# Arrays in PSUM for the selection of granules in a graph attention kernel

## The chip, the cores and the metric

The kernel runs on 1 core of one Trainium2 chip. The metric is the device time of one execution in microseconds (us), as a median over runs. Engines are named as in the profile: PE multiplies and transposes, DVE is the vector engine, ACT the scalar engine, POOL the GpSimd engine, SP the engine that only starts transfers here. SBUF is the working memory of 128 partitions, PSUM the smaller memory that PE writes its results to; DVE and ACT read and write both.

## What is computed

A graph attention network of two layers over 12500 service nodes and 200000 edges (plus a loop per node), and a dense layer on rows of its result.

```python
def gat_conv(x, src, dst, W, att_src, att_dst, bias, heads):
    h = (x @ W).reshape(N, heads, Fout)
    a_s = jnp.einsum('nhc,hc->nh', h, att_src)
    a_d = jnp.einsum('nhc,hc->nh', h, att_dst)
    e = jax.nn.leaky_relu(a_s[src] + a_d[dst], NEG_SLOPE)
    m = jax.ops.segment_max(e, dst, num_segments=N)
    ex = jnp.exp(e - m[dst])
    alpha = ex / (jax.ops.segment_sum(ex, dst, num_segments=N)[dst] + 1e-16)
    out = jax.ops.segment_sum(h[src] * alpha[:, :, None], dst, num_segments=N)
    return out.reshape(N, heads * Fout) + bias

g = gat_conv(service_emb, src, dst, W1, att_src1, att_dst1, b1, heads=2)
g = gat_conv(jax.nn.elu(g), src, dst, W2, att_src2, att_dst2, b2, heads=1)
x = jnp.concatenate([user_emb[user_idx], g[context_idx].reshape(2048, -1)], axis=1)
return x @ fc_w + fc_b          # 2048 x 256 by 256 x 12500
```

Only nodes that `context_idx` asks for need the second layer.

## The kernel before

The kernel has four stages. `weights_and_sort` sorts the edges, packed into integer keys of destination, a flag and source, over 128 partitions by 2048 columns (until some 457 us). `sum_messages` then runs twice, once for each attention layer. `finish_nodes` divides the sums, and `dense_layer` makes the final product.

In layer 1 the sorted edges form 26 groups of 64 tiles of 128 edges. For each group POOL starts 63 indirect transfers (L1379), each of which gathers 128 rows of the node table; the 64th tile is fetched row by row by SP (L1411). Rows lie in two halves of `fetched`, for even and odd groups. POOL begins on a group once the semaphore `summed` says that the group two before it is done: it starts out with two groups' credit, so groups 0 and 1 need not wait, and group 2 waits for the products of group 0. PE transposes the scores of a group once its rows have landed (L1435). DVE makes attention weights from them (L1528 to L1593), builds a one-hot matrix for each tile (L1620) and adds PE's product of it and the rows (L1456) into the accumulator (L1602). From group 3 on, finished nodes are converted between the tiles (`node_updates`).

Ahead of group 0, while POOL already gathers, the function `meanwhile` of `sum_messages` has two tasks for DVE. `index_tiles` (L630 to L660) makes row numbers and places for all tiles, with PE's transposes of them in the four PSUM arrays `ps_free`, the same that later take the sums. `choose_granules` (L904 to L1020) then finds the groups of four edges (granules) that lead to an asked node, for layer 2. It works on arrays of 128 x 2048, cut out of the space of the accumulator by `wide(n)`. They are, in order: three fields of the keys (L904 to L906); `asks`, `loops` and `others` (L908 to L910); two running sums along the columns, `state` and `until` (L915, L916); some short operations on one partition (L919 to L940); the row number of each edge (L943, L944, L947); `need`, `code` and the maximum over a granule (L949 to L951); packed keys (L953, L955), which ACT stores to memory; a running sum over granules (L956); then two one-hot matrices of 34 x 128 columns (L982), their difference (L986), and PE's and ACT's ranking of the granules (L884, L897). At the end it clears the accumulator (L1981). All DVE work stands in program order, so group 0's work on DVE begins only behind it.

DVE instructions count a semaphore up as they end; `mine.settle()` waits for all up to there. ACT converts `node` and `edge` from integers to floats (L889, L890) once DVE has signalled `fields_ready`, and DVE waits for that (`converted`) ahead of L943.

Of the kernel before, what the change touches and what calls it, by code (L numbers as in the profile page):

```python
# [83 lines left out]
SLOTS = 4  # L84
# [473 lines left out]
def index_tiles(nc, dram, keep, m, scratch, ps_free, rows_now, rows_copied):  # L558
# [45 lines left out]
    def tensor(pe):  # L604
        for n, (lo, hi) in enumerate(parts):
            pe.wait_ge(rows_ready, n + 1)
            for b in range(lo, hi):
# [3 lines left out]
                to = ps_free[b % 2]  # L611
                nc.tensor.transpose(to[:, 0:P], row[:, b, :], keep["ident"][:, :])
                nc.tensor.transpose(to[0:1, P:2 * P], node[:, b, 1:2], keep["ident"][:, :])
                nc.tensor.transpose(ps_free[2 + b % 2][:, 0:P], loop[:, b, :], keep["ident"][:, :]).then_inc(rows_turned, 1)

    def scalar(act):
        for b in range(BLOCKS):
            act.wait_ge(rows_turned, b + 1)
            nc.scalar.copy(keep["places"][:, b * P:(b + 1) * P], ps_free[2 + b % 2][:, 0:P]).then_inc(places_out, 1)
        act.wait_ge(places_out, BLOCKS)  # L620

    def vector(dve):
        v = nc.vector
        mine = Steps(dve, step)
        for n, (lo, hi) in enumerate(parts):
# [27 lines left out]
            for b in range(lo, hi):  # L653
                dve.wait_ge(rows_turned, b + 1)
                of, cols = ps_free[b % 2], slice(b * P, (b + 1) * P)
# [5 lines left out]
        dve.wait_ge(rows_out, BLOCKS)  # L661

# [121 lines left out]
def choose_granules(nc, dram, keep, m, scratch, ps_free, marked, clear):  # L784
# [14 lines left out]
    edges, nodes, asks, loops, others, state = (wide(n) for n in range(4, 10))  # L799
    until, need, own_row, row = wide(10), wide(11), wide(0), wide(4, I32)  # L800
# [15 lines left out]
    lane_wide = m.sbuf("lane_wide", [P, P])  # L816
# [49 lines left out]
    def tensor(pe):  # L866
# [14 lines left out]
        for n in range(SHIFTS):  # L881
            if n >= SLOTS:
                pe.wait_ge(ranked, n - SLOTS + 1)
            nc.tensor.matmul(ps_free[n % SLOTS][:, :], above[:, n, :], centred[:, :], start=True, stop=True  # L884
                             ).then_inc(spread, 1)

    def scalar(act):
        act.wait_ge(fields_ready, 1)
        nc.scalar.copy(nodes, node).then_inc(converted, 1)  # L889
        nc.scalar.copy(edges, edge).then_inc(converted, 1)  # L890
        store_packed(act)
        act.wait_ge(bounds_ready, 1)
        for n in range(SHIFTS):
# [3 lines left out]
            nc.scalar.activation(spare[:, n % 2, :], ps_free[n % SLOTS][:, :], ACT.Sign, bias=bounds[:, 0, n:n + 1], scale=-1.0,  # L897
                                 accum_out=counts[:, n:n + 1]).then_inc(ranked, 1)

    def vector(dve):  # L900
        v = nc.vector
        mine = Steps(dve, step)
        dve.wait_ge(keys_in, 16)
# [12 lines left out]
        mine.did(v.tensor_tensor_scan(until, asks, asks, 0.0, ALU.add, ALU.max))  # L916
# [44 lines left out]
        mine.did(v.tensor_scalar(lane_wide[:, :], keep["lane"][:, :], float(PER_TILE), None, ALU.mult))  # L961
        dve.wait_ge(totals_ready, 1)
# [1069 lines left out]
```

## Time and profile before

| what | value |
|---|---|
| median of 3 runs | 3446.54 us (3445.03 to 3447.77) |
| the profiled execution | 3446.13 us, span 3444.3 us |
| PE busy | 2001.0 us (58%) |
| DVE busy | 2563.7 us (74%) |
| ACT busy | 160.4 us (5%) |
| POOL busy | 1866.8 us (54%), of it 1707.9 us in the gathers of L1379 |

The span runs from the first to the last instruction of the profiled execution. Busy time is an average over stages: until some 457 us DVE sorts, from 469 to about 2800 us the two attention layers run with POOL's gathers under way almost all the time, and after that PE and the stores of the results fill the dense layer. In a timeline row stand the start and the duration in us, the engine, the line, the operation, its output and inputs by the program's names, its shape, and in brackets how long the engine was idle before it and what ended that. `graph_acc` is the accumulator, of which the arrays of `wide` are parts.

### The profile page before, as it was taken

To read this page: it belongs to the slowest core of one execution; us is meant where nothing else is said; L and a number is where in the kernel's file an instruction comes from. 1 tells how busy PE (TensorE), PEld (TensorE's weight loads), DVE (VectorE), ACT (ScalarE), POOL (GpSimd) and SP (SyncE) were. 2 spreads that over 40 slices of the span, in tenths; PEclk is the share of its full clock that TensorE was granted. 3 is DMA by queue.
4 is the path that set the end of the run, shared out by engine and by line. 5 is a ranking of instruction groups with operands and counts; after the bars stand their busy time and mean duration, and the time that the engine had idled before them with its cause. 6 is when DMAs were issued, how large, how long until landed. Compare 5 with 4: busy or idle time off the path is not lost. (4 is left out here: it accounts for less than half of the span.)

```text
span 3444.3 us, 45457 instructions
## 1 busy us (share of the span) xinstructions
PE 2001.0 (58%) x8007; PEld 1183.2 (34%) x8008; DVE 2563.7 (74%) x6024; ACT 160.4 (5%) x434; POOL 1866.8 (54%) x1934
## 2 busy tenths in 40 slices
PE   1221113665666655566666666555565246999999
PEld 1211101222232222223232322222233124888887
DVE  9999987777788877777887788777777355555554
ACT  0000002000000000000000000000000000100000
POOL 1410047777777777777777777777772753300000
PEclk6555555887888877778787788777787567999999
DMA  2100021111112111111111111111110116845544
GB/s 95 41 0 0 0 59 37 30 30 30 31 32 33 31 31 31 31 31 31 31 31 31 31 33 31 32 31 31 31 23 9 28 22 181 228 202 239 232 185 194
DMA packets 114074, 212.14 MB, mean 62 GB/s; under 512 B 67270, under 2 KB 70458, under 8 KB 101238
## 3 DMA queue, kind: packets, MB, share of 16 engines
q0 software_dynamic: 61184, 64.57, 12.7%
q1 hardware_dynamic: 38496, 123.94, 9.3%
q10 hardware_dynamic: 14096, 20.85, 1.8%
q14 instruction: 256, 2.10, 0.2%
q8 instruction: 42, 0.69, 0.1%
HBM read 94.66 MB, written 113.17 MB: 60 GB/s over the span
## 5 line engine op out<-in xcount | busy, mean ns | idle before, releaser
L1379 POOL DMA_INDIRECT layer_fetched<-table,layer_rows_now x1766 | 1707.9, 967 | 608.4 <-issue 535.4
L1456 PE MATMUL layer_ps_sum<-layer_onehot,layer_fetched 128*65 128x256 f32 (+1 forms) x3584 | 1171.0, 433 | 331.5 <-DVE layer_onehot L1620 265.6
L1620 DVE SCALAR_TENSOR_TENSOR layer_onehot<-layer_ps_weights,layer_places_now,layer_weights_now 128x256 f32<-128x256 f32 (+1 forms) x1792 | 821.4, 461 | 35.1 <-issue 34.0
L1456 PEld LDWEIGHTS layer_ps_sum<-layer_onehot,layer_fetched 128*65 128x65 f32 x3584 | 430.2, 152 | 950.6 <-DVE layer_onehot L1620 904.5
L1602 DVE TENSOR_TENSOR graph_acc<-graph_acc,layer_ps_sum 65x256 f32 (+1 forms) x1792 | 711.8, 397 | 48.6 <-PE layer_ps_sum L1456 30.3
L1851 DVE TENSOR_TENSOR dense_results<-dense_ps,dense_fc_b 128x500 f32<-128x500 f32 x400 | 271.3, 678 | 251.1 <-PE dense_ps L1906 251.1
L1906 PE MATMUL dense_ps<-dense_w_high,dense_x_low 128*128 128x500 f32 x800 | 312.4, 390 | 0.0
L1906 PE MATMUL dense_ps<-dense_w_high,dense_x_high 128*128 128x500 f32 x800 | 311.6, 390 | 0.0
L1906 PE MATMUL dense_ps<-dense_w_low,dense_x_high 128*128 128x500 f32 x800 | 311.5, 389 | 0.0
L1435 PE MATMUL layer_ps_scores<-all_ident,layer_fetched 128*64 128x128 f32 (+1 forms) x112 | 29.5, 413 | 314.4 <-DMA layer_fetched<-table,layer_rows_now 314.4
L1532 DVE TENSOR_TENSOR layer_own_loop<-layer_ps_scores,graph_marks 64x256 f32<-64x256 f32 (+1 forms) x30 | 11.9, 398 | 222.2 <-PE layer_ps_scores L1435 222.2
L1906 PEld LDWEIGHTS dense_ps<-dense_w_low,dense_x_high 128*128 128x128 f32 x800 | 150.9, 189 | 30.8
L1906 PEld LDWEIGHTS dense_ps<-dense_w_high,dense_x_high 128*128 128x128 f32 x800 | 150.8, 189 | 30.3
L1906 PEld LDWEIGHTS dense_ps<-dense_w_high,dense_x_low 128*128 128x128 f32 x800 | 150.7, 188 | 30.7 <-DVE dense_x_low L1838 0.2
L390 PE MATMUL sort_turned<-all_ident,sort_key_a 128*128 128x128 f32 x112 | 25.0, 416 | 222.5 <-DVE sort_key_a L532 222.5
L854 POOL IOTA layer_wanted<- 128x34 f32 x1 | 0.2, 178 | 267.9 <-POOLq L133 267.9
L1435 PEld LDWEIGHTS layer_ps_scores<-all_ident,layer_fetched 128*64 128x64 f32 (+1 forms) x112 | 14.8, 158 | 328.4 <-issue 326.5
L293 POOL DMA_INDIRECT all_ranks<-rank_of,sort_idx x48 | 54.3, 1131 | 126.8 <-DMA rank_of<-sort_rank 112.5
L1449 PE MATMUL layer_ps_weights<-all_ident,layer_z 64*128 64x64 f32 (+1 forms) x56 | 12.7, 321 | 167.5 <-ACT layer_z L1487 167.5
L1617 DVE TENSOR_TENSOR graph_acc<-graph_acc,layer_ps_small 65x2 f32 (+1 forms) x30 | 4.6, 154 | 129.7 <-issue 129.7
L390 PEld LDWEIGHTS sort_turned<-all_ident,sort_key_a 128*128 128x128 f32 x112 | 22.7, 225 | 224.7 <-DVE sort_key_a L532 224.7
L1120 DVE RECIPROCAL graph_nodes_now<-graph_nodes_now 128x512 f32<-128x512 f32 x24 | 80.5, 3353 | 0.8
(326 smaller groups left out, 1886.7 us busy)
## 6 DMA issues: line engine op xcount, KB each, us to landing
out<-dense_results SPq DMA_DIRECT2D x80, 1250.0 KB, 4.4
layer_fetched<-table SPq DMA_DIRECT2D x3328, 0.3 KB
layer_fetched<-table,layer_rows_now POOLq DMA_INDIRECT x1766, 2.5
dense_raw<-in_L_rec_fc_w ACTq DMA_DIRECT2D x4, 2500.0 KB, 12.8
dense_fc_b<-in_L_rec_fc_b ACTq DMA_DIRECT2D x5, 1250.0 KB, 13.1
table<-sort_table SPq DMA_DIRECT2D x1, 3369.1 KB
sort_nodes<-in_L_rec_service_emb SPq DMA_DIRECT2D x1, 3125.0 KB
sort_table<-in_L_rec_service_emb SPq DMA_DIRECT2D x1, 3125.0 KB
```

Source lines behind the costliest of these rows:

```text
L293: nc.gpsimd.indirect_dma_start(keep["ranks"][:, c:c + 1], None, dram["rank_of"], bass.IndirectOffsetOnAxis(ap=idx[:, c:c + 1], axis=0)).th ...
L390: last = nc.tensor.transpose(out, inp, ident[:, :])
L1120: nc.vector.reciprocal(nodes[:, 0, 0:blocks * P], nodes[:, 0, 0:blocks * P]).then_inc(inverted, 1)
L1379: nc.gpsimd.indirect_dma_start(fetched[:, r, :], None, table, bass.IndirectOffsetOnAxis(ap=rows_now[:, r:r + 1], axis=0)).then_inc(landed[ ...
L1435: t = nc.tensor.transpose(ps_scores[:, c, :], fetched[:, tiles, LOADS + c], ident[:, :])
L1449: nc.tensor.transpose(turned_weights[:, h, :], weight[:, h, :], ident[0:rows, 0:rows])
L1456: nc.tensor.matmul(ps_sum[r % SLOTS][0:LOADS, 0:heads * P], fetched[:, half * rows + r, 0:LOADS], onehot[:, r % SLOTS].rearrange("p h c -> ...
L1532: mine.did(v.tensor_tensor(own_loop[:, :, :], ps_scores[:, heads:both, :], marks[:, 2, at_marks, :].to_broadcast([rows, heads, P]), ALU.add))
L1602: v.tensor_tensor(to, to, ps_sum[q % SLOTS][0:LOADS, 0:heads * P].rearrange("p (h c) -> p h c", h=heads), ALU.add).then_inc(added, 1)
L1620: v.scalar_tensor_tensor(out=onehot[:, r % SLOTS, :, :], in0=lane_close.unsqueeze(1).to_broadcast([P, heads, P]), scalar=places_now[:, r:r ...
L1851: v.tensor_tensor(results[:, t % ring, piece(s)], ps[s][:, 0:cols], fc_b[:, slot, piece(s)], ALU.add).then_inc(biased, 1)
L1906: q = nc.tensor.matmul(ps[s][:, 0:cols], a[:, k, own], b[:, slot, k, piece(s)], start=(n == 0), stop=(n == len(terms) - 1))
```

## The change

The four PSUM arrays `ps_sum` become one of 4 x 512 columns, `ps_sums`, and `choose_granules` uses it as one array of 2048 columns. `asks`, `nodes` and `need` stand in it, one after the other. The second input of the running sum `until` becomes a column of zeros that is read again and again. The row number is made by two operations in place of three: `nodes` is overwritten in PSUM, and the second one writes integers at once. ACT converts the node numbers after the scans, in four pieces, since the array holds `asks` until then. The multiples of 32 for the one-hots, `lane_wide`, move to the PSUM array `ps_node`, and are made behind the wait for PE's totals. DVE waits at the end of indexing for ACT's last copy out of the PSUM arrays.

```diff
@@ choose_granules: arrays
-    edges, nodes, asks, loops, others, state = (wide(n) for n in range(4, 10))
-    until, need, own_row, row = wide(10), wide(11), wide(0), wide(4, I32)
+    in_psum = ps_free[:, :, :].rearrange("p s c -> p (s c)")
+    asks = nodes = need = in_psum
+    edges, loops, others, state = wide(4), wide(7), wide(8), wide(9)
+    until, own_row, row = wide(10), wide(11), wide(0, I32)
...
-    lane_wide = m.sbuf("lane_wide", [P, P])
+    zero = m.sbuf("zero", [P, 1])
+    zeros = zero[:, 0:1].to_broadcast([P, COLS])
+    lane_wide = keep["ps_node"][:, 384:384 + P]
@@ choose_granules: scalar
         act.wait_ge(fields_ready, 1)
-        nc.scalar.copy(nodes, node).then_inc(converted, 1)
         nc.scalar.copy(edges, edge).then_inc(converted, 1)
+        act.wait_ge(scanned, 1)
+        for s in range(SLOTS):
+            nc.scalar.copy(ps_free[:, s, :], node[:, s * 512:(s + 1) * 512]).then_inc(converted, 1)
         store_packed(act)
@@ choose_granules: vector
         mine = Steps(dve, step)
+        mine.did(v.memset(zero[:, :], 0.0))
         dve.wait_ge(keys_in, 16)
...
-        mine.did(v.tensor_tensor_scan(until, asks, asks, 0.0, ALU.add, ALU.max))
+        mine.did(v.tensor_tensor_scan(until, asks, zeros, 0.0, ALU.add, ALU.max))
...
-        dve.wait_ge(converted, 2)
-        mine.then(v.scalar_tensor_tensor(out=own_row, in0=nodes, scalar=1.0, in1=loops, op0=ALU.add, op1=ALU.mult))
-        mine.then(v.scalar_tensor_tensor(out=own_row, in0=edges, scalar=-1.0, in1=own_row, op0=ALU.add, op1=ALU.add))
+        dve.wait_ge(converted, 1 + SLOTS)
+        mine.then(v.scalar_tensor_tensor(out=nodes, in0=nodes, scalar=1.0, in1=loops, op0=ALU.add, op1=ALU.mult))
         dve.wait_ge(turned, 2)
         mine.did(v.tensor_copy(few[:, 1:2], ps_limit))
-        mine.then(v.tensor_copy(row, own_row))
+        mine.then(v.scalar_tensor_tensor(out=row, in0=edges, scalar=-1.0, in1=nodes, op0=ALU.add, op1=ALU.add))
...
-        mine.did(v.tensor_scalar(lane_wide[:, :], keep["lane"][:, :], float(PER_TILE), None, ALU.mult))
         dve.wait_ge(totals_ready, 1)
+        mine.did(v.tensor_scalar(lane_wide, keep["lane"][:, :], float(PER_TILE), None, ALU.mult))
         mine.then(v.tensor_copy(few[:, 2:4], ps_totals))
@@ index_tiles: vector
         dve.wait_ge(rows_out, BLOCKS)
+        dve.wait_ge(places_out, BLOCKS)
@@ sum_messages
-        ps_sum = [m.psum(f"ps_sum{s}", [P, 512]) for s in range(SLOTS)]
+        ps_sums = m.psum("ps_sums", [P, SLOTS, 512])
+        ps_sum = [ps_sums[:, s, :] for s in range(SLOTS)]
```

What stands in a row on DVE from the fields of the keys to the two scans, before (a scan is listed as SCALAR_TENSOR_TENSOR here; lines are those of the kernel before):

```order
L904 TENSOR_SCALAR graph_acc<-graph_acc 128x2048
L905 TENSOR_SCALAR graph_acc<-graph_acc 128x2048
L906 TENSOR_SCALAR graph_acc<-graph_acc 128x2048
L908 TENSOR_SCALAR graph_acc<-graph_acc 128x2048
L909 TENSOR_SCALAR graph_acc<-graph_acc 128x2048
L910 TENSOR_SCALAR graph_acc<-graph_acc 128x2048
L915 SCALAR_TENSOR_TENSOR graph_acc<-graph_acc 128x2048
L916 SCALAR_TENSOR_TENSOR graph_acc<-graph_acc 128x2048
```

The same place in the changed kernel, whose lines are some 8 further on:

```order
L910 MEMSET layer_zero 128x1
L912 TENSOR_SCALAR graph_acc<-graph_acc 128x2048
L913 TENSOR_SCALAR graph_acc<-graph_acc 128x2048
L914 TENSOR_SCALAR graph_acc<-graph_acc 128x2048
L916 TENSOR_SCALAR layer_ps_sums<-graph_acc 128x2048
L917 TENSOR_SCALAR graph_acc<-graph_acc 128x2048
L918 TENSOR_SCALAR graph_acc<-graph_acc 128x2048
L923 SCALAR_TENSOR_TENSOR graph_acc<-graph_acc,layer_ps_sums 128x2048
L924 SCALAR_TENSOR_TENSOR graph_acc<-layer_ps_sums,layer_zero 128x2048
```

The memset of `zero` is new; `asks` goes to `layer_ps_sums` (L916, before L908), and each scan has one input there or in the column of zeros.

DVE from the row numbers to the maximum over granules, before:

```order
L943 SCALAR_TENSOR_TENSOR graph_acc<-graph_acc 128x2048
L944 SCALAR_TENSOR_TENSOR graph_acc<-graph_acc 128x2048
L946 COPY layer_few<-graph_ps_node 128x1
L947 CAST graph_acc<-graph_acc 128x2048
L949 TENSOR_SCALAR graph_acc<-graph_acc,layer_few 128x2048
L950 SCALAR_TENSOR_TENSOR graph_acc<-graph_acc 128x2048
L951 TENSOR_REDUCE graph_nodes_now<-graph_acc 128x512
```

And now:

```order
L951 SCALAR_TENSOR_TENSOR layer_ps_sums<-layer_ps_sums,graph_acc 128x2048
L953 COPY layer_few<-graph_ps_node 128x1
L954 SCALAR_TENSOR_TENSOR graph_acc<-graph_acc,layer_ps_sums 128x2048
L956 TENSOR_SCALAR layer_ps_sums<-graph_acc,layer_few 128x2048
L957 SCALAR_TENSOR_TENSOR graph_acc<-graph_acc,layer_ps_sums 128x2048
L958 TENSOR_REDUCE graph_nodes_now<-layer_ps_sums 128x512
```

The conversion L947 is gone, the copy of `few` lies between the two remaining steps of the row numbers, and `need` goes to PSUM.

ACT from the copies of places to the ranking of granules, before:

```order
L619 COPY graph_places<-layer_ps_sum 128x128 x13
L889 CAST graph_acc<-graph_acc 128x2048
L890 CAST graph_acc<-graph_acc 128x2048
L851 DMA granules<-graph_acc 128x2048
L897 ACTIVATE graph_nodes_now,layer_counts<-layer_ps_sum,layer_bounds 128x512 x34
```

The same stretch of ACT in the changed kernel:

```order
L619 COPY graph_places<-layer_ps_sums 128x128 x13
L894 CAST graph_acc<-graph_acc 128x2048
L897 CAST layer_ps_sums<-graph_acc 128x512 x4
L856 DMA granules<-graph_acc 128x2048
L904 ACTIVATE graph_nodes_now,layer_counts<-layer_ps_sums,layer_bounds 128x512 x34
```

The conversion of 2048 columns of node numbers became four of 512 into `layer_ps_sums`, behind the edges' one.

## Rows read from the trace of the kernel before

**Rows 1.** POOL's waits, 480 to 2540 us: total us, times, longest us.
```profile
POOL layer_fetched L1379 <- issue: 491.8, 1613, 0.3
POOL layer_fetched L1379 <- PE layer_ps_sum L1456: 2.1, 7, 0.3
```

**Rows 2.** L1379 by stretch: us, POOL busy us (gathers), PE clock, DMA share.
```profile
494.10:546.35 52.25, 46.17 (x20) 0.53 0.21 46
501.30:524.10 22.80, 20.27 (x8) 0.50 0.08 14
533.90:543.80 9.90, 9.27 (x2) 0.50 0.08 15
599.10:649.00 49.90, 37.72 (x40) 0.93 0.18 30
```

**Rows 3.** POOL timeline: start us, duration us, operation [idle before].
```profile
494.13 2.32 POOL L1379 DMA_INDIRECT layer_fetched<-table,layer_rows_now  x1 [0.30 <-issue]
...
501.43 4.91 POOL L1379 DMA_INDIRECT layer_fetched<-table,layer_rows_now  x1 [0.30 <-issue]
...
539.33 4.30 POOL L1379 DMA_INDIRECT layer_fetched<-table,layer_rows_now  x1 [0.30 <-issue]
...
659.10 0.95 POOL L1379 DMA_INDIRECT layer_fetched<-table,layer_rows_now  x1 [0.30 <-issue]
```

**Rows 4.** DVE timeline, selection of granules; columns as in rows 3.
```profile
497.51 1.23 DVE L908 TENSOR_SCALAR graph_acc<-graph_acc 128x2048 f32<-128x2048 int32 x1
...
501.16 4.42 DVE L915 TENSOR_TENSOR_SCAN graph_acc<-graph_acc 128x2048 f32<-128x2048 f32 x1 [0.15 <-DVE graph_acc L910]
505.50 4.40 DVE L916 TENSOR_TENSOR_SCAN graph_acc<-graph_acc 128x2048 f32<-128x2048 f32 x1
...
513.36 2.29 DVE L943 SCALAR_TENSOR_TENSOR graph_acc<-graph_acc 128x2048 f32<-128x2048 f32 x1
...
518.09 1.22 DVE L947 CAST graph_acc<-graph_acc 128x2048 int32<-128x2048 f32 x1
...
532.10 0.16 DVE L963 COPY layer_few<-graph_ps_node 128x2 f32<-128x2 f32 x1 [0.80 <-PE graph_ps_node L875]
...
533.53 9.28 DVE L982 SCALAR_TENSOR_TENSOR graph_acc<-layer_lane_wide,layer_bounds 128x4352 bf16<-128x4352 f32 x2
...
582.95 0.42 DVE L1532 TENSOR_TENSOR layer_own_loop<-layer_ps_scores,graph_marks 64x256 f32<-64x256 f32 x1 [4.79 <-PE layer_ps_scores L1435]
```

**Rows 5.** DVE groups, 597 to 647 us: count, busy us, mean ns, idle before.
```profile
L1620 DVE SCALAR_TENSOR_TENSOR layer_onehot<-layer_ps_weights,layer_places_now,layer_weights_now 128x256 f32<-128x256 f32 x64 | 29.8, 469 | 1.7 <-issue 1.7
```

**Rows 6.** PE timeline, group 0 of layer 1.
```profile
581.76 1.04 PE L1435 MATMUL layer_ps_scores<-all_ident,layer_fetched 128*64 128x128 f32 x4 [13.49 <-DMA layer_fetched<-table,layer_rows_now]
...
623.55 23.34 PE L1456 MATMUL layer_ps_sum<-layer_onehot,layer_fetched 128*65 128x256 f32 x64 [1.84 <-DVE layer_onehot L1620]
```

**Rows 7.** DVE by stretch: L904 to L906, L909 and L910, L953 to L960, L986.
```profile
493.90:497.50 3.60, 3.54 (x4) 0.92 1.12 183
...
542.80:545.30 2.50, 2.44 (x2) 0.50 0.10 15
sum 14.40, DVE 13.86; mean DVE 3.46
```

**Rows 8.** DVE timeline: operations with PSUM on one side, and L1132 without.
```profile
576.73 0.29 DVE L1513 COPY layer_ps_weights<-all_lane 128x128 f32<-128x128 f32 x1
...
845.04 0.68 DVE L1117 TENSOR_SCALAR graph_nodes_now<-graph_ps_node 128x512 f32<-128x512 f32 x1
...
862.91 0.47 DVE L1132 TENSOR_SCALAR graph_nodes_now<-graph_nodes_now,all_b 128x512 f32<-128x512 f32 x1
```

**Rows 9.** ACT timeline: 512 columns read from PSUM.
```profile
547.44 0.69 ACT L897 ACTIVATE graph_nodes_now<-layer_ps_sum,layer_bounds 128x512 bf16<-128x512 f32 x1 [42.59 <-DVEq L993]
```

**Rows 10.** DVE and POOL timelines at the start of layer 1.
```profile
467.62 0.29 DVE L657 CAST layer_rows_now<-layer_ps_sum 128x128 int32<-128x128 f32 x1 [1.13 <-PE layer_ps_sum L614]
...
468.78 1.31 POOL L1379 DMA_INDIRECT layer_fetched<-table,layer_rows_now  x1 [7.34 <-DVE layer_rows_now L657]
```

More of the change, by code:

```diff
@@ L610, in tensor @@
                     pe.wait_ge(places_out, b - 1)
-                to = ps_free[b % 2]
+                to = ps_free[:, b % 2, :]
                 nc.tensor.transpose(to[:, 0:P], row[:, b, :], keep["ident"][:, :])
                 nc.tensor.transpose(to[0:1, P:2 * P], node[:, b, 1:2], keep["ident"][:, :])
-                nc.tensor.transpose(ps_free[2 + b % 2][:, 0:P], loop[:, b, :], keep["ident"][:, :]).then_inc(rows_turned, 1)
+                nc.tensor.transpose(ps_free[:, 2 + b % 2, 0:P], loop[:, b, :], keep["ident"][:, :]).then_inc(rows_turned, 1)
     def scalar(act):
@@ L618, in scalar @@
             act.wait_ge(rows_turned, b + 1)
-            nc.scalar.copy(keep["places"][:, b * P:(b + 1) * P], ps_free[2 + b % 2][:, 0:P]).then_inc(places_out, 1)
+            nc.scalar.copy(keep["places"][:, b * P:(b + 1) * P], ps_free[:, 2 + b % 2, 0:P]).then_inc(places_out, 1)
         act.wait_ge(places_out, BLOCKS)
@@ L654, in vector @@
                 dve.wait_ge(rows_turned, b + 1)
-                of, cols = ps_free[b % 2], slice(b * P, (b + 1) * P)
+                of, cols = ps_free[:, b % 2, :], slice(b * P, (b + 1) * P)
                 if b == 0:
@@ L883, in tensor @@
                 pe.wait_ge(ranked, n - SLOTS + 1)
-            nc.tensor.matmul(ps_free[n % SLOTS][:, :], above[:, n, :], centred[:, :], start=True, stop=True
+            nc.tensor.matmul(ps_free[:, n % SLOTS, :], above[:, n, :], centred[:, :], start=True, stop=True
                              ).then_inc(spread, 1)
@@ L896, in scalar @@
                 act.wait_ge(ranked, n - 1)
-            nc.scalar.activation(spare[:, n % 2, :], ps_free[n % SLOTS][:, :], ACT.Sign, bias=bounds[:, 0, n:n + 1], scale=-1.0,
+            nc.scalar.activation(spare[:, n % 2, :], ps_free[:, n % SLOTS, :], ACT.Sign, bias=bounds[:, 0, n:n + 1], scale=-1.0,
                                  accum_out=counts[:, n:n + 1]).then_inc(ranked, 1)
@@ L982, in vector @@
             mine.did(v.scalar_tensor_tensor(
-                out=to, in0=lane_wide[:, :].unsqueeze(1).to_broadcast([P, SHIFTS, P]), scalar=-1.0,
+                out=to, in0=lane_wide.unsqueeze(1).to_broadcast([P, SHIFTS, P]), scalar=-1.0,
                 in1=bounds[:, n, :].unsqueeze(2).to_broadcast([P, SHIFTS, P]), op0=ALU.add, op1=ALU.is_ge))
@@ L1328, in sum_messages @@
             sp_passed = m.sem("sp_passed")
-        meanwhile = meanwhile(m, ps_sum, rows_now, rows_copied, added) if meanwhile else {}
+        meanwhile = meanwhile(m, ps_sums, rows_now, rows_copied, added) if meanwhile else {}
         pairs = always // 2
```

## The prediction

> **What bounds the kernel now.** I read the POOL waits first. In layer 1 POOL issues 26 groups of 63 row gathers (L1379), and between 480 and 2540 us it waits for hardly anything: 1613 gathers come after the usual pause of 0.3 us, and the 7 noted as released by a matmul waited no longer, 0.3 us at most [rows 1]. So POOL's string of gathers, at 0.94 + 0.30 = 1.25 us each, sets the length of this stage, and DVE and PE wait for rows, not the other way round. A microsecond that one gather loses is lost to the whole kernel, as long as nothing else is late.
>
> Next, the length of a gather. From 599 to 649 us 40 gathers take 37.72 us, 0.943 each. From 494 to 546 us, while DVE selects granules, 20 gathers take 46.17 us [rows 2]. The excess is 46.17 - 20 x 0.943 = 27.3 us. Laying POOL beside DVE shows when it comes: the gather of 501.43 lasts 4.91 us and ends 0.76 us after the scan L915, which ran from 501.16 to 505.58; that of 539.33 spans the second half of L982 [rows 3, 4]. L915 and L982 each read two arrays from SBUF. The gather of 494.13 (2.32 us) lies under L904 and L905, which read one array and run at L908's pace, 1.23 us for 2048 columns, about twice as fast per column as L943's 2.29 [rows 3, 4]. In the calm stretch DVE is busy too, with L1620 above all, which reads one array from PSUM and one from SBUF [rows 5], and there gathers keep 0.943. So a gather stands still while DVE reads two arrays from SBUF or runs at the fast pace, and does not when one of two arrays lies in PSUM.
>
> The third thing to see is who comes next. DVE finishes selecting, makes two short scans and then idles 4.79 us before L1532, because PE's L1435 waits 13.49 us for group 0's gathers [rows 4, 6]. Group 0's products end at 623.55 + 23.34 = 646.89 us [rows 6]. Group 2's first gather, which overwrites group 0's rows and must wait for those products, starts at 659.10 us, straight after the gather before it [rows 3]. That wait is idle by 12.2 us now. It becomes the limit when POOL gets more than that.
>
> **The change, on POOL.** Of the 27.3 us, 8 gathers under L915 to L950 (20.27 us) and 2 under L982 (9.27 us) [rows 2] carry 29.54 - 10 x 0.943 = 20.1 us. Every long DVE operation in those two stretches now has its second array in PSUM, writes to PSUM, or is gone (the cast L947). The other 7.2 us lie under operations that stay as they are: L904 to L906, L909, L910, L953 to L956, L960, L986. Their phase against the gathers shifts. If each stopped a gather for its whole time, they would cost the 13.9 us for which DVE is busy with them [rows 7]. So POOL gets back between 27.3 - 13.9 = 13.4 and 27.3 us. I take 20.1, since the same operations cost 7.2 us in the trace. POOL would be ready for group 2 at 659.1 - 20.1 = 639.0 us (645.7 at the worst).
>
> **The change, on DVE.** Each item moves the end of the selection:
> - The memset of zero: one column, ahead of L904; 0.1 us, an estimate below the 0.16 us of the two-column L963 [rows 4].
> - L908 writes PSUM. L1117 and L1132 are one operation over 512 columns; it takes 0.68 us from PSUM and 0.47 us from SBUF [rows 8]. The fast pace is therefore lost; at L943's pace 2048 columns take 2.29 us in place of 1.23 [rows 4]: +1.06. A write of 2048 columns to PSUM is not in the trace; L1513 writes 128 in 0.29 us [rows 8]. Were the fast pace kept, the item would be 0.
> - L949 writes PSUM likewise, by the same step: +1.06, or 0.
> - Scans, L943, L944, L950, L951 and L982 run at one pace, L943's or slower; I take no change. L943 now reads and writes the same PSUM array. No row shows that; between 0 and, if reading and writing took turns, +2.3. I take 0, since L1620 keeps the plain pace with PSUM on one side [rows 5].
> - The cast L947 falls away, as L944 writes integers: 1.22 us [rows 4] and a gap of 0.04, -1.26.
> - The lane multiples now sit behind the wait at L963, whose 0.80 us of idle time covered them [rows 4]. Their cover is gone: 128 columns into PSUM are 0.29 us by L1513 [rows 8], some of it overlapped with the copy behind: +0.21.
> - ACT converts node numbers after the scans rather than before them, in four pieces. Their price is at most 0.69 us each, by L897's 512 columns [rows 9]: 2.8 us. Between the scans' end and L943 lie 513.36 - (505.50 + 4.40) = 3.5 us of small DVE work [rows 4], which hides them. At double price they would be 2.1 us late. Behind ACT only the store of packed keys is queued, due when DVE has made them, seven long operations later. The extra wait for ACT's last copy of places at the end of indexing costs nothing: ACT makes one copy of a block while DVE makes two.
>
> The sum is 0.10 + 1.06 + 1.06 - 1.26 + 0.21 = +1.2 us, between -0.9 (fast pace kept) and +5.6 (both doubts at their worst). Behind it DVE no longer waits for gathers: group 0's rows land some 20 us earlier, so L1532 follows the two scans at once. Group 0 moves by 1.2 - 4.8 = -3.6 us, and its products end at 643.3 us.
>
> **Where it meets.** POOL is ready at 639.0 us, the products at 643.3 us. POOL now waits. For its waking I take the first gather of all, at 468.78 us, 0.87 us after the copy it waited for (467.62 + 0.29) [rows 10]. Group 2 starts at 644.2 us instead of 659.1: **14.9 us earlier**. Some 5 us of what POOL saves is thus not cashed in. From there on POOL is the limit again: group 1's rows are there by 641 us, DVE starts it at about 648 and needs 64 us (582.95 to 646.89), so its products are done near 712, before POOL asks at 644.2 + 63 x 1.25 = 723 us. The later groups run at the old rhythm, and the rest is shifted whole. The profiled execution took 3446.1 us (span 3444.3), 0.4 below the median of the runs; minus 14.9 that gives **3431.2**, and 3431.6 from the median. I say 3431.4.
>
> **The rivals.**
> 1. *POOL isn't freed.* The gathers might stall for another reason than the second SBUF array, the sheer length of the operations say: L1620 takes only 0.47 us [rows 5]. Then DVE's +1.2 us goes into its 4.79 us of idle time and nothing changes: 3446. Against it: a stop would show even at 0.4 us, and 40 gathers average 0.943 [rows 2]. The Trainium skill (SBUF, "SBUF: two separate sides") has DVE and GpSimd share one pair of SBUF ports, taken by a DVE instruction with two SBUF inputs; by that rule, with which the gather of 501.43 agrees, this rival falls. Freed by half, POOL is ready at 649 and 10 us are gained.
> 2. *DVE gets faster as well.* If operations on two SBUF arrays were slowed by that, a PSUM array would halve L943, L944, L950 and L982: 3 x 1.15 + 4.6 = 8 us, group 0's products would end near 635, and POOL's own 639.0 would be the limit: 20.1 us, 3426. Against it: L1620, with one array in PSUM, takes 0.469 us for 256 columns [rows 5]; at half of L943's 1.12 ns a column it would be 0.14 us and a fixed cost larger than any small operation's here (L963: 0.16). The Trainium skill (Vector Engine (DVE) Microarchitecture Reference, "7. Points that are easy to get wrong") says that a scalar-tensor-tensor with two SBUF sources other than bf16 runs at half throughput; by it this rival would be the result; L1620 speaks against it.
> 3. *Slower.* One mechanism: DVE operations 2048 columns long run at half pace on PSUM. Those that touch PSUM now take 2.3 (L908) + 4.42 + 4.40 + 2.3 each for L943, L944, L949, L950 and L951 + 9.28 = 32 us, which would double. It decides once DVE is later by more than 4.8 + 659.1 - 646.9 - 0.9 = 16.1 us; at 32 + 1.2 group 2 would start 17 us later than now: 3463. For it: nothing longer than 512 columns touches PSUM in the rows. Against it: L1117's 512 columns take 0.68 us, no more than L943's pace and a fixed cost. If only the three writers doubled (+7), 8 us of gain would stay: 3438.
>
> **How the numbers follow.** Forecast (10 to 17 us gained): 0.80, with 17 from a DVE at -0.9 and 10 from one at +5.6 or a POOL freed by half. Rival 2: 0.04. Writers at half pace: 0.04. Rival 1: 0.08. Rival 3: 0.04. Measurements tell this kernel from no change at about 0.2%, 6.9 us. Faster: 0.80 + 0.04 + 0.04 = 0.88; same 0.08; slower 0.04. The range reaches from rival 2 to the writers at half pace, 3426 to 3438, and leaves out rivals 1 and 3.
>
> **What would show it.** In the changed kernel's profile the gathers from 501 to 524 us should take 0.94 us. PE's first L1435 should come near 570 us, right behind the selection's matmuls. DVE's idle time before L1532 should be gone, and L1532 start near 579.3. The 127th gather should show a wait of about 5 us for PE's sums and start near 644. L908 and L949 should take 2.3 to 2.4 us. The forecast is wrong if gathers under the long scans still last over 4 us, if that wait is missing, or if L1532 is later than 583 us.

## The result, and the profile of the changed kernel

| | before | after |
|---|---|---|
| median, measured side by side, 5 runs each | 3447.77 us (3445.03 to 3449.98) | 3432.30 us (3431.66 to 3433.11) |
| span of the profiled execution | 3444.3 us | 3431.3 us |
| POOL busy in the gathers | 1707.9 us | 1690.7 us |
| group 2's first gather | 659.10 us | 644.33 us |
| the 1512 gathers from there to the last of group 25 | 1894.7 us | 1897.3 us |

The ratio is 0.9958, with a 95% interval from 0.9946 to 0.9969: faster by 14.5 us (10.7 to 18.6); the two medians themselves lie 15.5 us apart. The prediction was 3431.4. Lines of the changed kernel stand 7 or 8 higher: the gathers are L1387 now.

POOL's gathers by stretch, as in [rows 2] (us, POOL busy us and gathers, clock, DMA share):

```profile
494.10:546.35 52.25, 41.10 (x37) 0.53 0.26 58
501.30:524.10 22.80, 17.32 (x19) 0.50 0.14 28
533.90:543.80 9.90, 7.46 (x9) 0.50 0.23 59
590.00:640.00 50.00, 36.92 (x40) 0.87 0.15 30
```

The stretch of the scans holds 19 gathers of 0.91 us (the first and the last are cut by its edges) instead of 8 of 2.5, that of the one-hots 9 instead of 2. POOL's waits, to set against [rows 1], and its timeline, against [rows 3]:

```profile
POOL layer_fetched L1387 <- issue: 494.5, 1622, 0.3
POOL layer_fetched L1387 <- PE layer_ps_sums L1464: 7.9, 9, 5.5
```

```profile
494.28 2.33 POOL L1387 DMA_INDIRECT layer_fetched<-table,layer_rows_now  x1 [0.30 <-issue]
496.91 1.53 POOL L1387 DMA_INDIRECT layer_fetched<-table,layer_rows_now  x1 [0.30 <-issue]
...
499.99 2.34 POOL L1387 DMA_INDIRECT layer_fetched<-table,layer_rows_now  x1 [0.30 <-issue]
502.64 0.94 POOL L1387 DMA_INDIRECT layer_fetched<-table,layer_rows_now  x1 [0.30 <-issue]
...
526.36 1.74 POOL L1387 DMA_INDIRECT layer_fetched<-table,layer_rows_now  x1 [0.30 <-issue]
528.40 2.42 POOL L1387 DMA_INDIRECT layer_fetched<-table,layer_rows_now  x1 [0.30 <-issue]
...
544.86 2.38 POOL L1387 DMA_INDIRECT layer_fetched<-table,layer_rows_now  x1 [0.30 <-issue]
...
637.87 0.94 POOL L1387 DMA_INDIRECT layer_fetched<-table,layer_rows_now  x1 [0.30 <-issue]
644.33 0.94 POOL L1387 DMA_INDIRECT layer_fetched<-table,layer_rows_now  x1 [5.51 <-PE layer_ps_sums L1464]
```

Six gathers are long between 490 and 550 us, all beside operations that the change left as they were. Their excess is 2.33 + 1.53 + 2.34 + 1.74 + 2.42 + 2.38 - 6 x 0.943 = 7.1 us, where it was 27.3. The last row is the new wait: POOL is done with group 1 at 638.8 us and needs PE's sums.

DVE's timeline, against [rows 4]:

```profile
497.66 2.29 DVE L916 TENSOR_SCALAR layer_ps_sums<-graph_acc 128x2048 f32<-128x2048 int32 x1
...
502.37 4.42 DVE L923 TENSOR_TENSOR_SCAN graph_acc<-graph_acc,layer_ps_sums 128x2048 f32<-128x2048 f32 x1 [0.15 <-DVE graph_acc L918]
506.71 4.40 DVE L924 TENSOR_TENSOR_SCAN graph_acc<-layer_ps_sums,layer_zero 128x2048 f32<-128x2048 f32 x1
...
514.36 2.30 DVE L951 SCALAR_TENSOR_TENSOR layer_ps_sums<-layer_ps_sums,graph_acc 128x2048 f32<-128x2048 f32 x1
...
516.77 2.28 DVE L954 SCALAR_TENSOR_TENSOR graph_acc<-graph_acc,layer_ps_sums 128x2048 int32<-128x2048 f32 x1
519.09 2.41 DVE L956 TENSOR_SCALAR layer_ps_sums<-graph_acc,layer_few 128x2048 f32<-128x2048 f32 x1
...
532.91 0.29 DVE L969 TENSOR_SCALAR graph_ps_node<-all_lane 128x128 f32<-128x128 f32 x1 [1.09 <-PE graph_ps_node L880]
...
534.69 9.28 DVE L989 SCALAR_TENSOR_TENSOR graph_acc<-graph_ps_node,layer_bounds 128x4352 bf16<-128x4352 f32 x2
...
579.28 0.39 DVE L1540 TENSOR_TENSOR layer_own_loop<-layer_ps_scores,graph_marks 64x256 f32<-64x256 f32 x1
```

The scans and one-hots take what they took (4.42, 4.40, 9.28); only the writers into PSUM are longer. The idle 4.79 us ahead of `own_loop` (L1532 before, L1540 now) are gone. PE's timeline, against [rows 6], and ACT's conversion of node numbers:

```profile
569.25 1.06 PE L1443 MATMUL layer_ps_scores<-all_ident,layer_fetched 128*64 128x128 f32 x4
...
624.70 18.72 PE L1464 MATMUL layer_ps_sums<-layer_onehot,layer_fetched 128*65 128x256 f32 x52 [0.21 <-DVE layer_onehot L1628]
```

```profile
511.19 2.14 ACT L897 CAST layer_ps_sums<-graph_acc 128x512 f32<-128x512 int32 x4 [6.93 <-DVEq L926]
```

PE turned group 0's scores 9 us before DVE asked for them, and finished group 0's products at 643.42 us, 0.91 us before POOL's waking. ACT ended at 513.33 us, 1.0 us ahead of L951.

### The profile page after: what moved, and what is told of

Its sections match the earlier page's. It is cut to its first block and busy times, and to the rows that moved or that the text cites. A ratio compares the mean times of both kernels' runs of the same rounds, so it can differ in the third digit from the quotient of the medians.

```text
span 3431.3 us, 45460 instructions
## 1 busy us (share of the span) xinstructions
PE 2003.4 (58%) x8007; PEld 1186.3 (35%) x8008; DVE 2565.4 (75%) x6024; ACT 160.9 (5%) x437; POOL 1850.4 (54%) x1934
## 5 line engine op out<-in xcount | busy, mean ns | idle before, releaser
L1387 POOL DMA_INDIRECT layer_fetched<-table,layer_rows_now x1766 | 1690.7, 957 | 612.4 <-issue 535.0
L1464 PE MATMUL layer_ps_sums<-layer_onehot,layer_fetched 128*65 128x256 f32 (+1 forms) x3584 | 1174.4, 435 | 328.9 <-DVE layer_onehot L1628 264.5
L1464 PEld LDWEIGHTS layer_ps_sums<-layer_onehot,layer_fetched 128*65 128x65 f32 x3584 | 434.2, 152 | 947.8 <-DVE layer_onehot L1628 899.8
L1610 DVE TENSOR_TENSOR graph_acc<-graph_acc,layer_ps_sums 65x256 f32 (+1 forms) x1792 | 715.8, 399 | 48.2 <-PE layer_ps_sums L1464 30.0
L1443 PE MATMUL layer_ps_scores<-all_ident,layer_fetched 128*64 128x128 f32 (+1 forms) x112 | 29.0, 408 | 288.1 <-DMA layer_fetched<-table,layer_rows_now 288.1
L1540 DVE TENSOR_TENSOR layer_own_loop<-layer_ps_scores,graph_marks 64x256 f32<-64x256 f32 (+1 forms) x30 | 11.9, 396 | 207.4 <-PE layer_ps_scores L1443 207.4
L1443 PEld LDWEIGHTS layer_ps_scores<-all_ident,layer_fetched 128*64 128x64 f32 (+1 forms) x112 | 14.9, 157 | 301.4 <-issue 299.4
(326 smaller groups left out, 1887.4 us busy)
## 6 DMA issues: line engine op xcount, KB each, us to landing
dense_fc_b<-in_L_rec_fc_b ACTq DMA_DIRECT2D x5, 1250.0 KB, 13.3
```

The source lines that it names most:

```text
L1387: nc.gpsimd.indirect_dma_start(fetched[:, r, :], None, table, bass.IndirectOffsetOnAxis(ap=rows_now[:, r:r + 1], axis=0)).then_inc(landed[ ...
L1443: t = nc.tensor.transpose(ps_scores[:, c, :], fetched[:, tiles, LOADS + c], ident[:, :])
L1464: nc.tensor.matmul(ps_sum[r % SLOTS][0:LOADS, 0:heads * P], fetched[:, half * rows + r, 0:LOADS], onehot[:, r % SLOTS].rearrange("p h c -> ...
L1540: mine.did(v.tensor_tensor(own_loop[:, :, :], ps_scores[:, heads:both, :], marks[:, 2, at_marks, :].to_broadcast([rows, heads, P]), ALU.add))
L1610: v.tensor_tensor(to, to, ps_sum[q % SLOTS][0:LOADS, 0:heads * P].rearrange("p (h c) -> p h c", h=heads), ALU.add).then_inc(added, 1)
```

## The experiments

Theory: gathers stand still under DVE's operations on two SBUF arrays; freed of that, POOL is ready some 20 us earlier; group 0's chain on DVE and PE lets it use 14.9 of them; and what group 2's start gains, the run gains. Rivals: one part alone does all of it; POOL's start does not carry to the end. For each run three numbers are read from the trace: the time from the first gather (which starts between 468.8 and 472.7 us) to group 2's first, the time of the 1512 later gathers (from the start of the first to the start of the last), and how many of these last over 1.05 us, with their excess over 0.944. The kernel before had medians of 3451.5, 3448.9, 3448.6 and 3448.4 us in the four later sessions; each ratio is to the one beside it.

The three numbers belong to the one execution that was profiled, median and ratio to 5 to 11 executions. The two need not agree: the profiled execution of e_onehots was the fastest of its 11 (3438.95 us), that of e_rows_need the slowest (3454.28).

| kernel | to group 2, us | 1512 later gathers, us | long ones: count, excess us | median us | ratio to before (95%) |
|---|---|---|---|---|---|
| before, first profile | 190.32 | 1894.66 | 22, 7.3 | | |
| after, first profile | 175.38 | 1897.28 | 32, 9.7 | 3432.30 | 0.9958 (0.9946 to 0.9969) |
| e_scans | 182.46 | 1900.26 | 32, 12.8 | 3449.04 | 0.9991 (0.9982 to 1.0000) |
| e_onehots | 182.19 | 1894.74 | 19, 6.5 | 3446.20 | 0.9983 (0.9974 to 0.9992) |
| e_rows_need | 184.13 | 1903.54 | 27, 11.9 | 3449.89 | 0.9994 (0.9985 to 1.0003) |
| e_late_before | 190.20 | 1904.23 | 34, 13.0 | 3456.00 | 1.0014 (1.0005 to 1.0023) |
| after_again | 175.32 | 1894.06 | 18, 5.7 | 3434.30 | 0.9960 (0.9947 to 0.9974) |
| e_late_after | 179.41 | 1901.71 | 37, 14.0 | 3443.84 | 0.9981 (0.9972 to 0.9990) |
| e_best | 171.46 | 1901.10 | 33, 13.3 | 3434.11 | 0.9957 (0.9944 to 0.9971) |
| before_again | 190.32 | 1895.69 | 24, 7.9 | 3448.16 | 0.9998 (0.9989 to 1.0007) |
| e_calm_before | 190.69 | 1891.22 | 3, 0.5 | 3442.00 | 0.9980 (0.9971 to 0.9989) |
| e_calm_after | 175.29 | 1888.57 | 3, 0.5 | 3426.23 | 0.9935 (0.9922 to 0.9949) |
| e_calm_best | 171.54 | 1888.75 | 4, 0.6 | 3421.77 | 0.9921 (0.9907 to 0.9934) |
| e_calm_late_before | 189.97 | 1888.45 | 6, 0.9 | 3441.47 | 0.9980 (0.9971 to 0.9989) |

### One part of the change at a time

**e_scans**: the kernel before, with `asks` in PSUM and the column of zeros. Like e_rows_need below, it also has the change's one PSUM array `ps_sums` and its wait at the end of indexing; code that is left out is marked by dots.

```diff
-    edges, nodes, asks, loops, others, state = (wide(n) for n in range(4, 10))
+    in_psum = ps_free[:, :, :].rearrange("p s c -> p (s c)")
+    asks = in_psum
+    edges, nodes, loops, others, state = (wide(n) for n in (4, 5, 7, 8, 9))
...
-        mine.did(v.tensor_tensor_scan(until, asks, asks, 0.0, ALU.add, ALU.max))
+        mine.did(v.tensor_tensor_scan(until, asks, zeros, 0.0, ALU.add, ALU.max))
```

> The kernel before with only the asked elements in PSUM (and zeros as the second input of the sum `until`); row numbers, needs and lane multiples stay in SBUF. Theory (a gather of POOL stands still while DVE reads two arrays from SBUF, and POOL is the limit until DVE's chain catches it): the gathers under the two scans fall from 4.9 and 4.0 us to 0.94, the others stay, so POOL gains 3.97 + 3.07 = 7.0 us (7.5 with what L908's slower write frees). DVE's chain is 1.2 us later and is not the limit. Time: 7 us below the kernel before, some 3440. Rival A (the gathers stall by the length of DVE's operations, and something else made the whole change faster): no gain here, 3447. Rival B (each part brings its share of the 15 us that the whole change brings, since POOL is freed less than the rows say): 7.0 / 20.1 x 15 = 5 us.

**e_onehots**: the kernel before, with the lane multiples alone in PSUM.

```diff
-    lane_wide = m.sbuf("lane_wide", [P, P])
+    lane_wide = keep["ps_node"][:, 384:384 + P]
...
-        mine.did(v.tensor_scalar(lane_wide[:, :], keep["lane"][:, :], float(PER_TILE), None, ALU.mult))
         dve.wait_ge(totals_ready, 1)
+        mine.did(v.tensor_scalar(lane_wide, keep["lane"][:, :], float(PER_TILE), None, ALU.mult))
```

> The kernel before with only the lane multiples in PSUM, so that the two one-hot operations (L982) read one array from SBUF. Theory: the two gathers under them fall from 4.97 and 4.30 us to 0.94, POOL gains 7.4 us, DVE's chain is 0.2 us later and not the limit: 7.4 us below the kernel before, some 3440. Rival A (length of the operations): 0. Rival B (shares of 15 us): 5.5 us.

**e_rows_need**: the kernel before, with `nodes` and `need` alone in PSUM, and the row number in two steps.

```diff
+    in_psum = ps_free[:, :, :].rearrange("p s c -> p (s c)")
+    asks, nodes = wide(6), in_psum
+    need = in_psum
...
-        mine.then(v.tensor_copy(row, own_row))
+        mine.then(v.scalar_tensor_tensor(out=row, in0=edges, scalar=-1.0, in1=nodes, op0=ALU.add, op1=ALU.add))
```

> The kernel before with only node numbers and needs in PSUM (and the row numbers in two operations); asked elements and lane multiples stay in SBUF. Theory: the four gathers under L943 to L950 lose 2.06 + 1.71 + 0.83 + 1.09 = 5.7 us less, DVE's chain is 0.2 us shorter: 5.7 us below the kernel before, some 3441. With the two other parts alone the sum is then 7.0 + 7.4 + 5.7 = 20.1 us, against 15 for all three at once. Rival A: 0. Rival B: 4.2 us.

The gathers by stretch, columns as above, in e_scans, in e_onehots and in e_rows_need:

```profile
501.30:524.10 22.80, 18.53 (x15) 0.50 0.16 28
533.90:543.80 9.90, 8.68 (x5) 0.50 0.35 121
```

```profile
501.30:524.10 22.80, 20.06 (x10) 0.50 0.09 14
533.90:543.80 9.90, 7.46 (x9) 0.50 0.37 100
```

```profile
501.30:524.10 22.80, 19.35 (x12) 0.50 0.12 20
533.90:543.80 9.90, 8.99 (x4) 0.50 0.26 86
```

Each part frees the gathers beside its own operations: moving 128 lane multiples into PSUM alone restores the nine gathers of the one-hots' stretch. (These stretches are cut at fixed times, and each kernel's operations shift a little against them.) At group 2's start the parts give 7.9, 8.1 and 6.2 us, 22.2 together, against 20.2 by which POOL is ready earlier in the whole change; there 14.9 arrive, because the wait for PE's sums takes the rest. So no part does all of it, and the shares of rival B (5, 5.5 and 4.2 us) are too small for these starts.

In time the three forecasts (7.0, 7.4 and 5.7 us) missed: the medians fell by 2.5, 5.3 and 1.6 us, and the interval of e_rows_need includes no change at all. These times alone would not refute rival B. In the profiles, the later gathers of e_scans and e_rows_need took 5.6 and 8.9 us longer than those of the kernel before. Those of e_onehots did not (0.1 us longer), and that execution was 7.2 us shorter than the first profiled one of the kernel before; its median fell by less.

### Lengthening DVE's chain

One more clearing of 65x4096 behind the last one; it repeats work and changes no value.

```diff
         clear(dve, 7 * COLS, last)
+        dve.wait_ge(added, SLOTS)
+        mine.then(v.memset(scratch[0:LOADS, 0:4096], 0.0))
```

> The kernel before with one more clearing of 65 x 4096 columns on DVE behind the last clearing of the selection, 4.3 us by the pace of the clearings there (14336 columns in 14.9 us). Clearings stall no gather in the trace. Theory: DVE's 4.79 us of idle time ahead of group 0's scores takes them up: within 0.5 us of the kernel before. Rival (DVE's chain, not POOL's gathers, sets the start of group 0 there): 4.3 us slower.

> The changed kernel with one more clearing of 65 x 4096 columns on DVE behind the last clearing of the selection, 4.3 us. Theory (in the changed kernel POOL waits for group 0's products, which stand at the end of DVE's chain): all of it is paid, 4.3 us slower than the changed kernel, and POOL's wait ahead of group 2 grows from 5.5 to 9.8 us. Rival (POOL's gathers, or something later, are still the limit): no change.

DVE's timeline of e_late_before, and POOL's of e_late_after:

```profile
576.72 3.47 DVE L1008 MEMSET graph_acc<- 65x4096 f32 x1 [0.92 <-DVE graph_acc L1983]
...
583.57 0.39 DVE L1534 TENSOR_TENSOR layer_own_loop<-layer_ps_scores,graph_marks 64x256 f32<-64x256 f32 x1
```

```profile
650.53 0.94 POOL L1389 DMA_INDIRECT layer_fetched<-table,layer_rows_now  x1 [9.97 <-PE layer_ps_sums L1466]
```

In the changed kernel DVE's chain is the limit: the clearing moves group 2's start by 4.1 us and lengthens POOL's wait from 5.5 to 10.0 us. In the kernel before the idle time ahead of `own_loop` takes it up, and group 2 starts as ever (190.20 against 190.32). Yet that run was 4.5 us longer, and e_late_after 9.5 us longer than after_again beside it, more than the 4.1. Both have later gathers that stall more (13.0 and 14.0 us of excess). So both forecasts held at group 2's start and missed in time: the step from there to the end was wrong.

### A shorter chain

**e_best**: the changed kernel; ACT clears 6144 of the accumulator's columns, and DVE's last clearing waits for PE's spreading matmuls alone instead of ACT's whole ranking.

```diff
@@ scalar, behind the node numbers
+        act.wait_ge(converted, 1 + SLOTS)
+        nc.scalar.copy(scratch[0:LOADS, COLS:4 * COLS], zero[0:LOADS, 0:1].to_broadcast([LOADS, 3 * COLS])
+                       ).then_inc(added, 1)
@@ vector
-        last = 7 * COLS + SHIFTS * P
-        clear(dve, 0, 7 * COLS)
-        clear(dve, last, HEADS1 * WIDTH)
+        half = 7 * COLS + SHIFTS * P // 2
+        mine.did(v.memset(scratch[0:LOADS, 0:COLS], 0.0))
+        mine.did(v.memset(scratch[0:LOADS, 4 * COLS:7 * COLS], 0.0))
+        mine.did(v.memset(scratch[0:LOADS, half:HEADS1 * WIDTH], 0.0))
+        dve.wait_ge(spread, SHIFTS)
+        mine.did(v.memset(scratch[0:LOADS, 7 * COLS:half], 0.0))
+        mine.settle()
+        dve.sem_inc(added, 3)
...
-        clear(dve, 7 * COLS, last)
```

> The changed kernel with DVE's chain shortened at the clearing of the accumulator: ACT clears 6144 of the 25600 columns while it would be idle (some 5.6 us behind its conversion of the node numbers), and DVE clears the array `below` with the rest rather than after the ranking, so that 2176 columns are left to clear once PE has read `above`. Theory: DVE ends the selection some 4.1 us earlier (ranking ends at 571.4, the remaining clearing at 571.8, in place of 576.0), group 0's products follow, and POOL, ready at 639.1, waits only about 1 us beyond its usual pause: 4 us below the changed kernel. Rival (the 5 us are lost elsewhere, or ACT's clearing delays the stored keys or the ranking): no gain. The gathers under the kept operations still lose their 6 to 7 us, so more than some 5 us can't come.

> The changed kernel once more, beside the next two on the same chip: some 14 to 15 us below the kernel before. It is their base line.

Group 2's first gather in e_best:

```profile
641.53 0.94 POOL L1394 DMA_INDIRECT layer_fetched<-table,layer_rows_now  x1 [1.85 <-PE layer_ps_sums L1471]
```

Group 2 starts 3.9 us sooner than in after_again, and the wait shrinks to 1.85 us: this kernel nearly cashes in what POOL saves. The time is the same as after_again's (3434.1 and 3434.3), not the 4 us less that were forecast. In the two profiles the later gathers take 7.0 us more, which more than undoes the 3.9; 4.2 us less, ahead of the first gather and behind the last one, make up for the rest. The start alone does not set the time.

### Taking the later stalls away

In the later gathers the excess lies mostly under two operations of `node_updates` on 128x512 (12.0 of the 13.0 us in e_late_before, 7.7 of the 9.7 in the first profile of the changed kernel): `below` (L1132 before), which runs at the fast pace from SBUF to SBUF, and `elu` (L1139), which reads two SBUF arrays. One of them in e_late_before, on POOL's timeline and on DVE's:

```profile
1265.92 1.89 POOL L1381 DMA_INDIRECT layer_fetched<-table,layer_rows_now  x1 [0.30 <-issue]
```

```profile
1266.31 0.68 DVE L1141 SCALAR_TENSOR_TENSOR graph_nodes_now<-graph_nodes_now 128x512 f32<-128x512 f32 x1
```

The gather ends 0.82 us after `elu` does, as the one of [rows 3] ended 0.76 us after its scan. Whether such a pair costs time depends on where the two engines stand against each other. An earlier pair of the same run costs nothing:

```profile
948.37 0.95 POOL L1381 DMA_INDIRECT layer_fetched<-table,layer_rows_now  x1 [0.30 <-issue]
```

```profile
948.82 0.68 DVE L1141 SCALAR_TENSOR_TENSOR graph_nodes_now<-graph_nodes_now 128x512 f32<-128x512 f32 x1
```

The ten profiles with these node updates hold 307 pairs of a later gather and an `elu` that overlap. In 142 of them `elu` starts at most 0.40 us after the gather and ends at least 0.15 us after the gather's start: each of these gathers ends 0.81 to 0.83 us after `elu` does. In the 130 in which `elu` starts 0.42 us or more after the gather, no gather lasts over 0.96 us. (In 33 `elu` ends within 0.1 us of the gather's start and costs nothing, and two fall between 0.40 and 0.42, one of each kind.) So the standing of the two engines sets each single loss.

The calm kernels remove the cause: `below` writes to the PSUM array, already read, that the update came from; ACT's exponential works in place there, and `elu` reads it.

```diff
@@ below
-        nc.vector.tensor_scalar(nodes[:, 1, 0:blocks * P], nodes[:, 0, 0:blocks * P], keep["b1"][:, 0:1], 0.0,
+        nc.vector.tensor_scalar(bank[:, 0:blocks * P], nodes[:, 0, 0:blocks * P], keep["b1"][:, 0:1], 0.0,
@@ elu
-        nc.vector.scalar_tensor_tensor(out=nodes[:, 2, 0:blocks * P], in0=nodes[:, 1, 0:blocks * P], scalar=-1.0,
+        nc.vector.scalar_tensor_tensor(out=nodes[:, 2, 0:blocks * P], in0=bank[:, 0:blocks * P], scalar=-1.0,
@@ parts
-        nc.scalar.activation(nodes[:, 1, 0:blocks * P], nodes[:, 1, 0:blocks * P], ACT.Exp).then_inc(parts_ready, 1)
+        nc.scalar.activation(bank[:, 0:blocks * P], bank[:, 0:blocks * P], ACT.Exp).then_inc(parts_ready, 1)
```

**before_again** is the kernel before once more; **e_calm_before**, **e_calm_after** and **e_calm_best** are this edit on the kernel before, the changed kernel and e_best; **e_calm_late_before** is this edit and the extra clearing on the kernel before.

> The kernel before once more, profiled beside the next three on the same chip. Group 2's first gather should start 190.3 us after the first gather of all (659.10 - 468.78 in the first profile). In the profiles so far the 1511 gathers from there to the last one of layer 1 lost between 3.6 and 18.2 us to stops, mostly under two operations of the node updates (L1132, fast pace, and L1139, two arrays from SBUF). Theory: this loss differs from execution to execution and from kernel to kernel with the phase of DVE against the gathers; for this run anything from 4 to 18 us.

> The kernel before with one edit in the node updates: the clipped values go to the PSUM array that holds the sums, ACT takes their exponential there, and the last step reads it from there, so that neither L1132 nor L1139 runs at the fast pace or reads two arrays from SBUF. Theory: the stops behind group 2 fall to some 1.5 us (the two short scans of each group remain), and the time falls by what the kernel before loses there on this chip, 3 to 15 us, with less spread; group 2 starts where it did, 190.3 us after the first gather. Rival (the later stops have another cause, or POOL isn't the limit there): no change.

> The changed kernel with the same edit in the node updates. Theory: with the later stops gone, what the changed kernel gains against the kernel before with that edit is what the start of group 2 gains, 190.3 - 175.4 = 14.9 us. Rival (part of the gain is given back later for another reason): clearly less.

> The changed kernel with the shorter clearing (ACT clears 6144 columns, `below` is cleared early) and the same edit in the node updates. Without that edit its group 2 started 3.9 us earlier than the changed kernel's, but its gathers lost 10.6 us later against 3.6, and the time did not fall. Theory: with the later stops gone the 3.9 us show, 18.8 us below the kernel before with the edit, the fastest of all. Rival (the shorter clearing costs later what it gains): no faster than the changed kernel with the edit.

> The kernel before with the node updates' scratch in PSUM (as in e_calm_before, so that no later gather stalls under them) and, behind the last clearing, one more clearing of 65x4096 on VectorE, which does nothing for the result. In the kernel before this clearing left group 2's start where it was (190.20 us after the first gather, against 190.32) and yet the run was 4.5 us longer; the question is whether that length belongs to the clearing or to the later gathers. Theory A (VectorE has 4.79 us idle ahead of L1532 that take the clearing's 3.5 to 4.3 us, and the later gathers, which no longer stall, hand the start on unchanged): group 2's first gather 190.2 to 190.7 us after the first one, the 1512 gathers from there to the last one 1891 us as in e_calm_before, ratio to the kernel before .998 as there. Theory B (the clearing costs its time by itself, in whatever place): the start 4.1 us later or the 1512 gathers 4 us longer, ratio .9992.

Groups by line and shape, 664 to 2540 us (count, busy us, mean ns), of e_late_before and of e_calm_late_before, which differ by this edit alone:

```profile
L1381 POOL DMA_INDIRECT layer_fetched<-table,layer_rows_now x1489 | 1422.4, 955 | 454.3 <-issue 453.7 <-PE layer_ps_sum L1458 0.6
...
L1141 DVE SCALAR_TENSOR_TENSOR graph_nodes_now<-graph_nodes_now 128x512 f32<-128x512 f32 x22 | 15.0, 681 | 0.0
...
L1134 DVE TENSOR_SCALAR graph_nodes_now<-graph_nodes_now,all_b 128x512 f32<-128x512 f32 x22 | 10.7, 488 | 0.0
```

```profile
L1381 POOL DMA_INDIRECT layer_fetched<-table,layer_rows_now x1501 | 1418.1, 945 | 457.7 <-issue 455.9 <-PE layer_ps_sum L1458 1.8
...
L1134 DVE TENSOR_SCALAR graph_ps_node<-graph_nodes_now,all_b 128x512 f32<-128x512 f32 x22 | 16.4, 743 | 0.0
...
L1141 DVE SCALAR_TENSOR_TENSOR graph_nodes_now<-graph_ps_node,graph_nodes_now 128x512 f32<-128x512 f32 x22 | 14.9, 679 | 0.0
```

In the same stretch there are 12 gathers more, 10 ns shorter each; `below` costs DVE 5.7 us more in all, and the kernel is faster all the same. The long later gathers go from between 18 and 37 to between 3 and 6, and in the 111 pairs of a gather and an `elu` in the four calm profiles no gather lasts over 0.96 us. The kernel before gains 6.9 us by the edit alone (e_calm_before, 0.9980). With the stalls gone the start counts in full: e_calm_after is 15.8 us faster than e_calm_before beside it (group 2's start is 15.4 sooner), e_calm_best 4.5 faster than e_calm_after (start 3.8 sooner). The extra clearing shows no cost now: e_calm_late_before has the ratio of e_calm_before, 0.9980 (either good to 3 us), and no later start, where e_late_before lost 4.5 us. So the clearing by itself had not cost that time. In the profile of e_late_before the later gathers had: they took 9.6 us more than in the kernel before, 5.7 of it in long ones and the rest mostly in a slightly slower pace of all (see the end of the next section). e_calm_best, at 0.9921, is the fastest kernel of all, 26.9 us below the kernel before.

## Why the prediction was right, and where it was not

- **POOL freed.** 20.1 us were expected back and 27.3 - 7.1 = 20.2 came. What remains, 7.1 us, is close to the 7.2 taken for the kept operations, far from the bound of 13.9. The 63rd gather, of whose rows PE's first L1443 has need, starts at 558.78 us instead of 579.22, and that L1443 at 569.25 ("near 570").
- **DVE's chain.** L1540 was due at 579.3 and started at 579.28. L916 became longer by the 1.06 us expected (2.29 for 1.23); L956 takes 2.41 us, 0.1 above the pace assumed. Reading and writing one PSUM array (L951: 2.30) costs nothing. The lane multiples take 0.29 us as in [rows 8]. ACT's four copies took 2.14 us and stayed hidden.
- **Where it meets.** Products at 643.42 (643.3), waking after 0.91 us (0.87), group 2 at 644.33 (644.2), a wait of 5.5 us (some 5).
- **Rival 1** falls with the gathers of 0.94 us under scans of 4.4 us; e_scans, e_onehots and e_rows_need each show it for one group of operations. The trace before spoke against it already: no gather took more than 0.95 us beside this clearing, which reads no array, nor inside the reciprocals of the node updates, which read one array and take 3.35 us each.

```profile
551.10 12.01 DVE L1981 MEMSET graph_acc<- 65x14336 f32 x1 [2.93 <-issue]
```

- **Rival 2** falls: with one array in PSUM the scans take 4.42 and 4.40 us, the row numbers 2.30 and 2.28, the one-hots 9.28, all as before. The Trainium skill (Vector Engine (DVE) Microarchitecture Reference, "7. Points that are easy to get wrong") would have a scalar-tensor-tensor with two float SBUF sources at half throughput; by the rows, 2.29 us for two SBUF arrays [rows 4] against 2.30 with one in PSUM, no such loss is seen, and the measurement decides.
- **Rival 3** falls on the same rows: 2048 columns in PSUM take 2.28 to 2.41 us.
- **The step that missed** is "the later groups run at the old rhythm, and the rest is shifted whole". There is no fixed rhythm: the 1512 later gathers took 1894.1 to 1904.2 us in the ten profiles with the old node updates. In the first pair of profiles they took 2.6 us more after the change than before, and what follows the last of them 0.9 us less, so that the spans differ by 13.0 us where group 2's start differs by 14.8. Rows of those groups were read for their waits, which were all 0.3 us; a stall does not stand there but in the gather's own length, and the 40 gathers of 0.943 us came from a stretch ahead of group 3, without node updates. That the total came out within 1 us is luck in this step: the change's stalls happened to be like those of the kernel before. For e_scans, e_rows_need, e_best or e_late_before the same step is wrong by 3.7 to 5.4 us.

Left open: what sets the engines' standing to each other, and with it the number of later stalls, in a given program and execution (the 11 times of e_onehots alone reach from 3438.95 to 3449.37 us); no run set it. After taking off the excess of the long ones, the later gathers still differ by up to 4 us (1887.4 to 1891.7). Most of that is a slightly slower pace in three profiles, e_rows_need, e_late_before and e_calm_before, where the median gather takes 947 ns and not 944; why is not known. What follows the last of them differs by 6 us and was not traced further.

## What to carry to other kernels

Where POOL's transfers are the limit, look for long transfers and read what DVE runs beside them; one operand moved to PSUM frees them at the same DVE pace, unless the operation had the fast pace. Then ask which chain sets the next start: here DVE's clearing and PE's products kept back a quarter of the gain. And price a shift to the end only after reading the lengths, not the waits, of what comes later: a rhythm that depends on chance meetings moves by more than small gains are worth.

## What the runs showed of the hardware, unexpected

- A gather whose recorded start comes first is held all the same: that of 1265.92 started 0.39 us before `elu` and still took 0.95 us too long, and 53 more that started 0.17 to 0.40 us ahead of an `elu` were held as well; those 0.42 us or more ahead were left alone. DVE pays nothing: `elu` takes 681 ns where many gathers stall beside it and 679 where none does. The Trainium skill (SBUF — State Buffer, "SBUF: two separate sides") describes an exclusive lock that goes to whichever instruction starts first. Counted from the recorded starts, these rows go against it; but when within its span a gather asks for the ports is not recorded, so they do not settle it.
- The fast pace holds a gather later in its span too: `below` at 0.48 us, starting 0.37 to 0.56 us after a gather, has it end 0.12 us after `below` does, in all 53 such pairs of the ten profiles (1.16 us long at most), where `elu` costs nothing from 0.42 us on.
- Short operations count as well: `below` and `elu`, 0.48 and 0.68 us long and 22 of each, cost most of the 6 to 14 us that later gathers lose (6.2 of 7.3 in the first profile, 12.0 of 13.0 in e_late_before).
- A target in PSUM costs the fast pace (1.23 to 2.29 us for 2048 columns, 0.49 to 0.74 for 512), and in exchange gathers beside it run on.
